# Group norm and a directional convolution on eight cores: loads and stores issued by GpSimd, stack copies by SP

## The chip, the cores and the metric

One Trainium2 chip, eight cores. The batch of 128 images is cut into eight shares of 16; each core runs the same program on its own share and the cores exchange nothing. The metric is the device time of the slowest core in microseconds. The profile shown is that of core 1, the slowest core of the profiled execution. The engines are called by their rows: PE is TensorE (PEld its weight load), DVE is VectorE, ACT is ScalarE, POOL is GpSimd, SP only issues transfers; SPq is SP's own sequence of issues.

## What is computed

An image has 128 channels of 48 x 48 pixels. It is normalised in 32 groups of four channels, goes through depthwise convolutions (32 centre channels with 3 x 3 taps, four groups of 24 channels with five taps along a row, a column and the two diagonals), is mixed across channels by small matrices, and is added to the input:

```python
def reference(x, ...):
    xn = _gn(x)                       # 32 groups, mean and variance over 4 channels x 48 x 48
    yc, yh, yv, yd1, yd2 = ...        # depthwise convolutions of the five parts of xn
    out_cen = mix(cen2cen, yc) + mix(par2cen, yh + yv) + mix(dia2cen, yd1 + yd2)
    od_cen = mix(cen2dir, yc)
    out_dirs = [od_cen + mix(dir2dir, t) for t in (yh, yv, yd1, yd2)]
    return x + jnp.concatenate([out_cen] + out_dirs, axis=1)
```

## The kernel before, in words

**Tiles.** An image stands in SBUF as `images[:, slot, :]`, 128 partitions (channels) of 2304 pixels; there are `XR` = 10 slots. It is worked in `NCH` = 5 chunks of 10, 10, 10, 10 and 8 rows of pixels (480 or 384 columns). With `B` = 16 images there are `T` = 80 chunks, numbered through; "step t" is the step in which TensorE convolves chunk t.

**The way of an image.** SP loads it in two halves (`load(m, h)`, chunks 0 to 2 and 3 to 4). VectorE takes `bn_stats` of each chunk (L520), and a short chain over VectorE, TensorE (`means` L749, `variances` L757) and ScalarE gives scale and bias. ScalarE normalises each chunk twice: to float32 (`xn_piece`, L432, a ring of three pieces) and to float16, the high part (`split`, L438). GpSimd subtracts the two and writes the low part in float16 (`low_part`, L381). There are two `split` buffers.

**The stack.** The convolution contracts over 128 partitions that hold, for each of 32 channels of a group, copies of high and low part. So `split` is copied by DMA into `stacked` (three buffers): copies 0 and 1 from the high part, copy 2 from the low part, each into every fourth partition (`stack_copy`, L269). A copy is cut into three pieces by `PARTS` = (8, 24), (0, 8), (24, 32): the first has 16 destination partitions and 64 rows of 2398 numbers, the other two have 8 partitions and 32 rows each. So an image has nine pieces. Before the change SP issues the three pieces of part 0, GpSimd the six others (`stack_rest`), straight after the last low part of the image. The first two images are stacked differently (`stack_first`, 32 partitions, all by SP), and that stays.

**Behind it.** TensorE convolves a chunk with 36 matmuls (L725, four tiles of 32 columns side by side) into `y_ps`; ScalarE and VectorE turn it into a high and a low float16 part (`y_hi` L454, `y_lo` L612); TensorE mixes channels three steps later (L738), VectorE adds the residual into `images` (L619), and the image is stored in halves (`store(m, h)`).

**What sets the order.** Each engine's order is written out by hand, by steps. Loads stand at step 5m - 22 (first half) and two steps later, VectorE reads them at step 5m - 18; the stores of image m stand at step 5m + 17 and four steps later, fewer steps later for the last images. The stack is written when the chunks of the image are normalised, some seven steps before TensorE starts the image. On SP these all stand in one sequence, and before a load or store SP waits until TensorE has finished the step's predecessor (`begun`); a stack piece waits for the high parts (`hi_made`) or, for copy 2, the low parts (`lo_made`), and for TensorE to be done with the old content of the buffer. TensorE waits at the first chunk of an image for all its pieces (`wait_stacked`), and ScalarE waits for the same before it overwrites a `split` buffer (`place_free`). The last image is stored by chunks from SP.

## Time and profile before

| | |
|---|---|
| median of 3 runs | 238.14 us (234.96 to 241.34) |
| the profiled execution | 238.36 us |
| its span on the slowest core | 236.6 us (the eight cores: 230.1 to 236.6) |
| busy on core 1: TensorE, VectorE, ScalarE, GpSimd | 87%, 72%, 68%, 59% of the span |
| DMA, mean over 16 engines | 68.03 MB, 288 GB/s over the span |
| queue of SP; queue of GpSimd | 54.50 MB, 66.9%; 12.91 MB, 16.3% of the engines' span |
| granted TensorE clock, mean | 0.989 on core 1, 0.984 to 0.996 over the cores |

The span is the time from the first to the last instruction; the rest of the profiled execution's time, 1.8 us, lies outside it. A DMA instruction's own duration in the trace is the time of its issue; the transfer goes on behind it, and "us to landing" is the time from the issue until the data are signalled. "DMA share" is the mean busy share of the core's 16 DMA engines in a stretch; it can come out a little over one in short stretches.

### The profile page before, as it was taken

Reading aid. Unit: us, or ns where it says so; the run is one execution under the profiler, and the core shown is the slowest. Engines: PE = TensorE matmul, PEld = TensorE weight load, DVE = VectorE, ACT = ScalarE, POOL = GpSimd, SP = SyncE. Lnnn points to the kernel's source line nnn. Section 1 sums busy time; section 2 is a strip of 40 time slices with the busy share of each in tenths; the row PEclk is TensorE's granted clock in tenths of the full one; section 3 lists DMA queues with packets and bytes.
Section 4 is the critical chain, followed back from the end, with each engine's and each line's share of the span. In section 5 each row is a group of like instructions: output and inputs, shape, how many; then the busy total and the mean of one; then the engine's idle time right before and its main releaser. Section 6 shows DMA issues by size and latency. Waiting matters only on the chain.

```text
span 236.6 us, 9727 instructions; the slowest of 8 cores (230.1 to 236.6 us)
## 1 busy us (share of the span) xinstructions
PE 206.8 (87%) x4130; PEld 166.0 (70%) x4130; DVE 171.5 (72%) x406; ACT 160.6 (68%) x253; POOL 140.3 (59%) x178
## 2 busy tenths in 40 slices
PE   0097779998899999979979999999999999999990
PEld 0054455896587687757748999979998868998660
DVE  4489788867888777885857878788888755545461
ACT  8152795699577777876767878788888878532320
POOL 9457877769933747565484767675767676620000
PEclk9999997999999999999999999999999999999998
DMA  7899984869778799999989799999996989397424
GB/s 140 269 313 313 294 325 128 269 247 294 272 240 280 281 302 329 337 328 374 266 269 369 270 347 359 346 358 288 386 348 261 372 324 372 118 364 268 202 111 167
DMA packets 21931, 68.03 MB, mean 288 GB/s; under 512 B 6016, under 2 KB 7936, under 8 KB 21888
## 3 DMA queue, kind: packets, MB, share of 16 engines
q1 hardware_dynamic: 15168, 54.50, 66.9%
q0 software_dynamic: 6720, 12.91, 16.3%
q8 instruction: 33, 0.54, 1.0%
q14 instruction: 10, 0.08, 0.1%
HBM read 19.05 MB, written 18.87 MB: 160 GB/s over the span
## 4 chain that ended last, share of the span: by engine, by line
PE 72%; DVE 9%; ACT 7%; issue 4%; DMA 3%; POOL 2%; SPq 1%; DVEq 0%; ACTq 0%; POOLq 0%
PE y_ps L725 53%; PE out_ps L738 17%; ACT split L438 3%; DMA images<-x 3%; DVE piece_stats L520 3%; ACT xn_piece L432 2%; ACT y_sb L454 1%; POOL stacked L269 1%; DVE split L604 1%; DVE y_sb L612 1%; DVE images L619 1%; POOL split L381 1%; SPq L312 1%; PE stat_ps L757 1%; PE stat_ps L749 0%
## 5 line engine op out<-in xcount | busy, mean ns | idle before, releaser
L725 PE MATMUL y_ps<-stacked,conv_w 128*32 128x480 f16 (+1 forms) x2880 | 173.8, 363 | 4.6 <-issue 4.6
L725 PEld LDWEIGHTS y_ps<-stacked,conv_w 128*32 128x32 f16 x2880 | 121.2, 97 | 28.9 <-issue 8.9
L381 POOL TENSOR_TENSOR split<-xn_piece,split 128x480 f16<-128x480 f32 (+1 forms) x75 | 76.8, 1033 | 56.4 <-ACT split L438 54.3
L454 ACT ACTIVATE y_sb<-y_ps,y_scale 128x480 f16<-128x480 f32 (+1 forms) x80 | 51.5, 643 | 53.3 <-PE y_ps L725 53.3
L612 DVE SCALAR_TENSOR_TENSOR y_sb<-y_ps,y_scale,y_sb 128x480 f16<-128x480 f32 (+1 forms) x80 | 55.5, 693 | 43.3 <-ACT y_sb L454 42.7
L738 PE MATMUL out_ps<-y_sb,mix_w 128*32 128x480 f16 (+1 forms) x960 | 74.0, 361 | 0.3 <-issue 0.2
L438 ACT ACTIVATE split<-images,norm_bias,norm_scale 128x480 f16<-128x480 f32 (+1 forms) x80 | 60.1, 761 | 2.7 <-DVE norm_bias L563 2.7
L432 ACT ACTIVATE xn_piece<-images,norm_bias,norm_scale 128x480 f32<-128x480 f32 (+1 forms) x71 | 53.9, 760 | 0.3 <-POOL split L381 0.3
L520 DVE BATCH_NORM_STATS2 piece_stats<-images 128x6 f32<-128x480 f32 (+1 forms) x80 | 49.3, 629 | 5.3 <-DMA images<-x 5.3
L738 PEld LDWEIGHTS out_ps<-y_sb,mix_w 128*32 128x32 f16 x960 | 44.3, 97 | 9.0 <-issue 1.2
L619 DVE SCALAR_TENSOR_TENSOR images<-out_ps,images 128x480 f32<-128x480 f32 (+1 forms) x80 | 49.9, 627 | 0.0
L269 POOL DMA_DIRECT2D stacked<-split x84 | 45.7, 546 | 2.5 <-issue 0.4
L749 PE MATMUL stat_ps<-chan_stats,tables 128*32 128x1 f32 x128 | 5.3, 173 | 16.4 <-DVE chan_stats L524 16.4
L749 PEld LDWEIGHTS stat_ps<-chan_stats,tables 128*32 128x32 f32 x128 | 5.7, 111 | 18.8 <-DMA tables<-tables_in 11.4
L757 PEld LDWEIGHTS stat_ps<-spread,tables 128*32 128x32 f32 x128 | 6.3, 115 | 4.1 <-DVE spread L535 3.3
L765 PE MATMUL out_ps<-stacked 128*96 128x480 f16 x34 | 9.0, 432 | 0.0
L459 ACT ACTIVATE std<-stat_ps,eps 128x1 f32<-128x1 f32 x16 | 4.0, 250 | 6.9 <-PE stat_ps L757 6.9
L360 POOL MEMSET stacked<- 128x5212 uint32 (+1 forms) x2 | 7.7, 3898 | 0.3 <-POOLq L848 0.3
L541 DVE RECIPROCAL newton<-std 128x1 f32<-128x1 f32 x16 | 2.6, 163 | 7.2 <-ACT std L459 7.1
L757 PE MATMUL stat_ps<-spread,tables 128*32 128x1 f32 x128 | 5.5, 174 | 2.6 <-DVE spread L535 2.6
L765 PEld LDWEIGHTS out_ps<-stacked 128*96 128x96 f16 x34 | 4.9, 146 | 3.7 <-issue 1.8
L367 POOL TENSOR_SCALAR images<-images,norm_scale,norm_bias 128x480 f32<-128x480 f32 x2 | 2.3, 1179 | 6.3 <-DVE norm_bias L563 6.3
(40 smaller groups left out, 50.3 us busy)
## 6 DMA issues: line engine op xcount, KB each, us to landing
stacked<-split SPq DMA_DIRECT2D x42, 299.8 KB, 4.2
stacked<-split POOLq DMA_DIRECT2D x84, 149.9 KB, 4.8
images<-x SPq DMA_DIRECT2D x15, 720.0 KB, 7.7
out<-images SPq DMA_DIRECT2D x15, 720.0 KB, 7.4
images<-x SPq DMA_DIRECT2D x16, 432.0 KB, 7.8
out<-images SPq DMA_DIRECT2D x15, 432.0 KB, 7.5
stacked<-split SPq DMA_DIRECT2D x6, 375.0 KB, 4.4
stacked<-split SPq DMA_DIRECT2D x6, 224.5 KB, 3.9
```

What stands on the lines that cost most here:

```text
L269: eng.dma_start(stacked[SLOTS * a + copy:SLOTS * (b - 1) + copy + 1:SLOTS, e, :, BASE:BASE + SPAN], split[SLOTS * a:SLOTS * b, n, copy // ...
L381: nc.gpsimd.tensor_tensor(rows(split[:, m % NR, 1, :], at, ROWS[c]), xn(t).rearrange("p (r w) -> p r w", w=HW), rows(split[:, m % NR, 0, : ...
L432: return nc.scalar.activation(xn(t), pixels(images[:, m % XR, :], c), ACT.Identity, bias=norm_bias[:, m % 4:m % 4 + 1], scale=norm_scale[: ...
L438: nc.scalar.activation(rows(split[:, m % NR, 0, :], ROW0[c] * PITCH, ROWS[c]), px.rearrange("p (r w) -> p r w", w=HW), ACT.Identity, bias= ...
L454: nc.scalar.activation(y_sb[:, t % YS, 0, 0:n], y_ps[:, t % YR, 0:n], ACT.Identity, scale=y_scale[:, 0:1]).then_inc(y_hi_made, 1)
L520: nc.vector.bn_stats(piece_stats[:, m % 2, c, :], pixels(images[:, s, :], c)).then_inc(stats_made, 1)
L612: nc.vector.scalar_tensor_tensor(y_sb[:, t % YS, 1, 0:n], y_ps[:, t % YR, 0:n], y_scale[:, 0:1], y_sb[:, t % YS, 0, 0:n], ALU.mult, ALU.su ...
L619: nc.vector.scalar_tensor_tensor(px, out_ps[:, t % OR, 0:ROWS[c] * HW], 1.0 / Y_SCALE, px, ALU.mult, ALU.add).then_inc(added, 1)
L725: mm = nc.tensor.matmul(y_ps[WIDE * j:WIDE * (j + 1), t % YR, 0:ROWS[c] * HW], conv_w16[:, j, k, :], rows(stacked[:, m % ER, j, :], BASE + ...
L738: mm = nc.tensor.matmul(out_ps[own, t % OR, 0:n], mix_w16[:, w, own], y_sb[:, t % YS, y, 0:n], start=(k == 0), stop=(k == 2))
L757: mm = nc.tensor.matmul(stat_ps[own, 2 * (m % 2) + 1:2 * (m % 2) + 2], group_mean[:, own], spread[:, :], start=True, stop=True)
L765: nc.tensor.matmul(out_ps[0:96, 0, 0:TILES * 120], stacked[:, ER - 1, 0, 0:96], stacked[:, ER - 1, :, 0:120], start=True, stop=True)
```

## The change

The loads from image 5 on and all stores but those of the last image leave SP and are issued by GpSimd, in the same order by step, between its low parts: before the low part of chunk t come the transfers of every step whose normalising has reached t. They no longer wait for `begun`. Their loads signal `later_loaded`, which VectorE waits for instead. In turn GpSimd's `stack_rest` goes, and SP issues all nine pieces of an image, which now share one semaphore. Loads of images 0 to 4, `stack_first` and the last image's stores stay on SP.

```diff
             else:
                 n = m // ER + (1 if m % ER == 2 else 0)
-                eng.wait_ge(stack_loaded[m % ER], 16 * COPIES * n)
-                eng.wait_ge(rest_loaded[m % ER], 16 * 2 * COPIES * n)
+                eng.wait_ge(stack_loaded[m % ER], 16 * len(PARTS) * COPIES * n)
...
-            for t in range(T + STORE_LAG[-1] + STORE_GAP):
+            for t in range(T):
                 for m in range(2, B):
                     if t == normalised_step(m) + 1:
                         for copy in range(COPIES):
-                            stack_copy(sp, m, copy, 0, stack_loaded[m % ER])
-                for m in range(B - 1):
-                    for h in range(2):
-                        if t == NCH * m + 2 + STORE_LAG[m] + STORE_GAP * h:
-                            begun(t)
-                            store(m, h)
-                for m in range(LOADED, B):
-                    for h in range(2):
-                        if t == max(0, NCH * m - LOAD_AHEAD) + 2 * h:
-                            begun(t)
-                            load(m, h)
+                            for part in range(len(PARTS)):
+                                stack_copy(sp, m, copy, part, stack_loaded[m % ER])
...
-            def stack_rest(m):
-                for copy in range(COPIES):
-                    for part in (1, 2):
-                        stack_copy(pool, m, copy, part, rest_loaded[m % ER])
+            def load(m, h):
+                if m == XR - 1:
+                    wait_low(pool, NCH - 1)
+                    pool.wait_ge(first_lo_made, len(VECTOR_LOW))
+                wait(pool, stored[m % XR][h], 16 * (m // XR))
+                pool.dma_start(half(images[:, m % XR, :], h),
+                               half(x_d[m, :, :], h)).then_inc(later_loaded[m % XR][h], 16)
+
+            def store(m, h):
+                pool.wait_ge(added, NCH * m + HALVES[h][1] + 1)
+                pool.dma_start(half(out_d[m, :, :], h), half(images[:, m % XR, :], h)).then_inc(stored[m % XR][h], 16)
...
-            stack_rest(2)
+            step = 0
             for t in range(3 * NCH, T):
+                while normalised(step) <= t:
+                    transfers(step)
+                    step += 1
                 low_part(t)
-                if t % NCH == NCH - 1:
-                    stack_rest(t // NCH)
+            for step in range(step, T + STORE_LAG[-1] + STORE_GAP):
+                transfers(step)
```

How the order moves, at three places. On SP before the change, from the load of image 8's first half to image 9's, around the stack copies of image 5 (`stacked<-split` is a stack piece, destination partitions x 4 x 2398; `images<-x` a load, `out<-images` a store):

```order
L286 DMA images<-x 128x1440 [waits y_made]
L269 DMA stacked<-split 16x4x2398 [waits hi_made,y_made,stack_zeroed2] x2
L269 DMA stacked<-split 16x4x2398 [waits lo_made,y_made,stack_zeroed2]
L286 DMA images<-x 128x864 [waits y_made]
L290 DMA out<-images 128x864 [waits added,y_made]
L290 DMA out<-images 128x1440 [waits added,y_made]
```

On SP after the change, the nine pieces of one image (image 3; every later image has the same rows):

```order
L273 DMA stacked<-split 16x4x2398 [waits hi_made,y_made,stack_zeroed0]
L273 DMA stacked<-split 8x4x2398 [waits hi_made,y_made,stack_zeroed0] x2
L273 DMA stacked<-split 16x4x2398 [waits hi_made,y_made,stack_zeroed0]
L273 DMA stacked<-split 8x4x2398 [waits hi_made,y_made,stack_zeroed0] x2
L273 DMA stacked<-split 16x4x2398 [waits lo_made,y_made,stack_zeroed0]
L273 DMA stacked<-split 8x4x2398 [waits lo_made,y_made,stack_zeroed0] x2
```

Nothing else stands between them and the next image's, so SP goes from one stack to the next.

On GpSimd before the change, from the last low parts of image 2 on (`split<-xn_piece,split` is a low part; 128x8x48 is the fifth chunk of an image):

```order
L381 TENSOR_TENSOR split<-xn_piece,split 128x8x48 [waits hi_made]
L269 DMA stacked<-split 8x4x2398 [waits hi_made,stack_zeroed2] x4
L269 DMA stacked<-split 8x4x2398 [waits lo_made,stack_zeroed2] x2
L381 TENSOR_TENSOR split<-xn_piece,split 128x10x48 [waits hi_made] x4
L381 TENSOR_TENSOR split<-xn_piece,split 128x8x48 [waits hi_made]
```

The same place after the change, where the loads of image 5 and image 6's first half come in:

```order
L359 TENSOR_TENSOR split<-xn_piece,split 128x8x48 [waits hi_made]
L376 DMA images<-x 128x1440
L376 DMA images<-x 128x864
L359 TENSOR_TENSOR split<-xn_piece,split 128x10x48 [waits hi_made] x4
L376 DMA images<-x 128x1440
L359 TENSOR_TENSOR split<-xn_piece,split 128x8x48 [waits hi_made]
```

The loads of image 5 now stand behind all low parts of image 2; before, the first of them stood on SP ahead of that image's stack.

On GpSimd after the change, in the steady part, around the first half of image 9 (`waits first_lo_made,lo_made`), with the stores of images 0 and 1:

```order
L381 DMA out<-images 128x864 [waits added]
L359 TENSOR_TENSOR split<-xn_piece,split 128x10x48 [waits hi_made]
L381 DMA out<-images 128x1440 [waits added]
L359 TENSOR_TENSOR split<-xn_piece,split 128x10x48 [waits hi_made]
L376 DMA images<-x 128x1440 [waits first_lo_made,lo_made]
L359 TENSOR_TENSOR split<-xn_piece,split 128x8x48 [waits hi_made]
```

Where six stack pieces stood together behind an image's low parts, four transfers of 128 partitions now stand one by one between them.

## Rows read from the trace of the kernel before

**Rows 1.** The page: span, busy time of each engine, shares of the chain

```profile
span 236.6 us, 9727 instructions; the slowest of 8 cores (230.1 to 236.6 us)
...
PE 206.8 (87%) x4130; PEld 166.0 (70%) x4130; DVE 171.5 (72%) x406; ACT 160.6 (68%) x253; POOL 140.3 (59%) x178
...
PE 72%; DVE 9%; ACT 7%; issue 4%; DMA 3%; POOL 2%; SPq 1%; DVEq 0%; ACTq 0%; POOLq 0%
```

**Rows 2.** Stretches: us, each engine's busy time, PE clock, DMA share, GB/s

```profile
148.00:160.00 12.00, 12.00 (x257) 9.96 (x252) 9.96 (x25) 9.82 (x17) 8.57 (x13) 1.00 0.97 352
160.00:172.00 12.00, 12.00 (x265) 11.64 (x259) 10.08 (x25) 9.95 (x17) 8.16 (x11) 1.00 0.95 338
```

**Rows 3.** DMA issues: queue, count, KB each, median us to landing

```profile
stacked<-split SPq DMA_DIRECT2D x42, 299.8 KB, 4.2
stacked<-split POOLq DMA_DIRECT2D x84, 149.9 KB, 4.8
images<-x SPq DMA_DIRECT2D x15, 720.0 KB, 7.7
...
images<-x SPq DMA_DIRECT2D x16, 432.0 KB, 7.8
```

**Rows 4.** A short stretch, columns as in rows 2

```profile
53.50:54.00 0.50, 0.50 (x17) 0.49 (x12) 0.50 (x2) 0.50 (x1) 0.50 (x2) 1.00 0.95 393
```

**Rows 5.** SP in order of time: start us, us, queue, line, transfer, count

```profile
33.76 0.57 SPq L286 DMA_DIRECT2D images<-x  x1
...
70.33 0.35 SPq L290 DMA_DIRECT2D out<-images  x1
...
86.26 0.34 SPq L286 DMA_DIRECT2D images<-x  x1
...
143.67 1.83 SPq L269 DMA_DIRECT2D stacked<-split  x3
...
169.78 2.02 SPq L286 DMA_DIRECT2D images<-x  x1
...
179.89 2.78 SPq L269 DMA_DIRECT2D stacked<-split  x3
```

**Rows 6.** GpSimd in order of time, the idle time ahead in brackets

```profile
41.07 3.41 POOL L269 DMA_DIRECT2D stacked<-split  x6
...
88.42 1.08 POOL L381 TENSOR_TENSOR split<-xn_piece,split 128x480 f16<-128x480 f32 x1 [1.47 <-ACT split L438]
90.68 0.89 POOL L381 TENSOR_TENSOR split<-xn_piece,split 128x384 f16<-128x384 f32 x1 [1.18 <-ACT split L438]
91.51 3.42 POOL L269 DMA_DIRECT2D stacked<-split  x6
```

**Rows 7.** Issues of stack pieces: ns min/median/max, first and last start us

```profile
L269 POOL DMA_DIRECT2D stacked<-split x84: 537/537/745, 41.1 to 207.9; - x84
L269 SPq DMA_DIRECT2D stacked<-split x42: 536/542/1692, 40.2 to 205.9; - x42
```

**Rows 8.** Loads of L286 on SP, from issue to landing

```profile
DMA to landing us min/median/max: 5.4/7.7/13.1
```

**Rows 9.** VectorE in order of time: two statistics of loads, one spread

```profile
45.70 0.65 DVE L520 BATCH_NORM_STATS2 piece_stats<-images 128x6 f32<-128x480 f32 x1
46.27 0.26 DVE L535 TENSOR_SCALAR spread<-mean_gap,chan_stats 128x1 f32<-128x1 f32 x1
...
98.47 0.65 DVE L520 BATCH_NORM_STATS2 piece_stats<-images 128x6 f32<-128x480 f32 x1
```

**Rows 10.** TensorE and ScalarE in order of time

```profile
47.23 0.22 PE L757 MATMUL stat_ps<-spread,tables 128*32 128x1 f32 x4
...
48.92 1.79 PE L725 MATMUL y_ps<-stacked,conv_w 128*32 128x384 f16 x36
50.43 0.65 ACT L454 ACTIVATE y_sb<-y_ps,y_scale 128x480 f16<-128x480 f32 x1
...
103.75 1.22 PE L725 MATMUL y_ps<-stacked,conv_w 128*32 128x480 f16 x17
```

More of the change, by code:

```diff
@@ L167, in build @@
         stored = [[sem(f"stored{s}_{h}") for h in range(2)] for s in range(XR)]
+        later_loaded = [[sem(f"later_loaded{s}_{h}") for h in range(2)] for s in range(XR)]
+        last_stored = sem("last_stored")
         gaps_zeroed = sem("gaps_zeroed")
@@ L192, in build @@
         first_stacked = [[sem(f"first_stacked{m}_{h}") for h in range(2)] for m in range(2)]
-        rest_loaded = [sem(f"rest_loaded{s}") for s in range(ER)]
         y_made = sem("y_made")
@@ L257, in mixed_by, with half @@
             return min(T, max(0, t + 1 - MIX_LAG))
+        def half(ap, h):
+            first, last = HALVES[h]
+            return ap[:, ROW0[first] * HW:(ROW0[last] + ROWS[last]) * HW]
         def stack_copy(eng, m, copy, part, done):
@@ L275, in _ @@
         def _(sp):
-            def half(ap, h):
-                first, last = HALVES[h]
-                return ap[:, ROW0[first] * HW:(ROW0[last] + ROWS[last]) * HW]
             def load(m, h):
-                if m == XR - 1:
-                    wait_low(sp, NCH - 1)
-                    sp.wait_ge(first_lo_made, len(VECTOR_LOW))
-                wait(sp, stored[m % XR][h], 16 * (m // XR))
                 sp.dma_start(half(images[:, m % XR, :], h), half(x_d[m, :, :], h)).then_inc(loaded[m % XR][h], 16)
-            def store(m, h):
-                sp.wait_ge(added, NCH * m + HALVES[h][1] + 1)
-                sp.dma_start(half(out_d[m, :, :], h), half(images[:, m % XR, :], h)).then_inc(stored[m % XR][h], 16)
-            def begun(t):
-                wait(sp, y_made, min(t, T))
             def stack_first(m, copy, h):
@@ L347, in _ @@
                 sp.dma_start(pixels(out_d[B - 1, :, :], c),
-                             pixels(images[:, (B - 1) % XR, :], c)).then_inc(stored[(B - 1) % XR][0], 16)
+                             pixels(images[:, (B - 1) % XR, :], c)).then_inc(last_stored, 16)
+            sp.wait_ge(last_stored, 16 * NCH)
             for s in range(XR):
                 for h in range(2):
-                    own = [m for m in range(s, B, XR) if m < B - 1]
-                    sp.wait_ge(stored[s][h], 16 * (len(own) + (NCH if s == (B - 1) % XR and h == 0 else 0)))
+                    sp.wait_ge(stored[s][h], 16 * len([m for m in range(s, B, XR) if m < B - 1]))
         @block.gpsimd
@@ L391, in weight_table, with transfers @@
                                         ALU.mult).then_inc(weights_made, 1)
-            def stack_rest(m):
-                for copy in range(COPIES):
-                    for part in (1, 2):
-                        stack_copy(pool, m, copy, part, rest_loaded[m % ER])
+            def load(m, h):
[8 more added lines that the diff above has]
+                pool.dma_start(half(out_d[m, :, :], h), half(images[:, m % XR, :], h)).then_inc(stored[m % XR][h], 16)
+            def transfers(step):
+                for m in range(B - 1):
+                    for h in range(2):
+                        if step == NCH * m + 2 + STORE_LAG[m] + STORE_GAP * h:
+                            store(m, h)
+                for m in range(LOADED, B):
+                    for h in range(2):
+                        if step == max(0, NCH * m - LOAD_AHEAD) + 2 * h:
+                            load(m, h)
             for e in range(ER):
@@ L518, in stats_piece @@
                 elif c in (HALVES[0][0], HALVES[1][0]):
-                    dve.wait_ge(loaded[s][c // HALVES[1][0]], 16 * len([i for i in range(1, m + 1) if i % XR == s]))
+                    h = c // HALVES[1][0]
+                    if m < LOADED:
+                        dve.wait_ge(loaded[s][h], 16)
+                    else:
+                        dve.wait_ge(later_loaded[s][h], 16 * len([i for i in range(LOADED, m + 1) if i % XR == s]))
                 nc.vector.bn_stats(piece_stats[:, m % 2, c, :], pixels(images[:, s, :], c)).then_inc(stats_made, 1)
```

## The prediction

> **What bounds the kernel now.** I read the page's head first, then the chain of waits, then the busy times in stretches of one image, then the DMA issues, then the timelines of SP, GpSimd, VectorE and TensorE around one image. All of it is core 1, the slowest. TensorE is busy for 87% of the span and holds 72% of the chain that ended last [rows 1]. In the middle of the run it is busy for 12.00 of 12.00 us in both stretches, and there the DMA engines stand at 0.97 and 0.95, mean 0.96 [rows 2]. So there are two limits side by side: TensorE sets the pace, and DMA is 4% short of setting it. The pace is read from SP: the stack copies of image 10 are issued at 143.67 and those of image 13 at 179.89 [rows 5], three images in 36.22 us, 12.07 us each.
>
> What one image moves [rows 3]: a load of 720 + 432 = 1152 KB, a store of the same tile, 1152 KB, three SP stack pieces of 299.8 KB (899.4) and six GpSimd pieces of 149.9 KB (899.4). That is 4102.8 KB, or 262.6 kB for each of 16 engines. The fullest half microsecond that I found without a share over one moved 393 GB/s at a share of 0.95 [rows 4], so an engine that is busy moves 393 / 0.95 / 16 = 25.9 GB/s, and the image costs each engine 10.1 us. Measured it is 0.96 x 12.07 = 11.6 us: crowding stretches the packets by 1.14.
>
> **The change part by part.**
>
> *Loads and stores go from SP to GpSimd.* 22 loads and 30 stores leave SP; the bytes are the same. What GpSimd pays for one is not in the trace. It pays 537 ns (smallest and median) for issuing a stack piece of 8 x 4 = 32 rows [rows 7]; a load or store has 128 rows. Below, it is the same 0.54 us; above, it goes with the rows, 4 x 0.537 = 2.15 us. An image has four such transfers beside its low parts, 4 x 1.08 + 0.89 = 5.2 us ([rows 6]; 0.89 is the short chunk): 7.3 to 13.8 us of work in 12.07. I take the middle, 1.35 us each, 10.6 us: hidden in GpSimd's waits for ScalarE; if the cover is gone, rival 2 prices it. Six stack issues leave (91.51, 3.42 us [rows 6]), which frees nothing that TensorE waits for.
>
> *When the loads start.* A load was let go when TensorE had begun a chunk; now it stands in GpSimd's order behind a low part. Image 5's first half was issued at 33.76 [rows 5]. Now it comes after the last low part of image 2, where the stack pieces of that image now start, at 41.07 [rows 6]. With 5.4 us (smallest) to 7.7 us (median) to landing [rows 8] it lands at 46.5 to 48.8, and VectorE wants it at 45.70: 0.8 to 3.1 us late. Behind that wait on VectorE stands image 4's spread, 46.27 to 46.53 [rows 9], which TensorE takes at 47.23 [rows 10]: 0.7 us of slack. TensorE then has this chunk done by 48.92, but ScalarE fetches it only at 50.43 [rows 10], another 1.5 us. Together 2.2 us of cover: between nothing and 0.9 us, and with the slow end of the issue (2.15 for 0.54) 2.5 us. I take nothing. In the steady run, image 9's first half was issued at 86.26 and lands after the median at 94.0; VectorE reads it at 98.47 [rows 5, 9], 4.5 us to spare. Now it follows the low part that ends at 88.42 + 1.08 = 89.5 [rows 6], which leaves 1.3 us.
>
> *All nine stack pieces on SP.* Image 6's high parts are ready by 90.68; GpSimd then issued its six from 91.51 to 94.93 [rows 6], and the last, plus 4.8 us to landing [rows 3], was there at about 99.2. SP issues a piece in 0.54 us [rows 7], so nine take 4.9 us, from 90.68 to 95.5: the end of the issue stays. TensorE starts image 6 at 103.75 [rows 10]; so the stack has 4.5 us to spare. Neither queue of issues costs anything by itself.
>
> What can cost is which engines carry the pieces. A piece of part 0 has 16 destination partitions, the other two have 8. A GpSimd piece has half the bytes of an SP piece and yet lands later, 4.8 against 4.2 us [rows 3]: that fits pieces that use only eight engines, though it doesn't prove it. As long as such pieces take turns over the two halves, the mean share tells the load of each. No row shows SP issuing one. Bounds: if the pieces from SP are spread evenly, nothing changes (10.1 us bare, 11.6 as measured). If they all take the same eight engines, each of these carries (1152 + 1152 + 899.4) / 16 + 899.4 / 8 = 312.6 KB an image, 320.1 kB, which is 12.4 us bare and 14.1 us with the stretch of 1.14, while the other eight have 205 kB, 7.9 us bare. Both values are over TensorE's 12.07. I take the same eight as the likelier case, because every such piece looks the same to the queue and carries nothing of what the one before it used, and a value between, 13.2 us: the crowding that makes the stretch shrinks when half of the engines idle a third of the time.
>
> The Trainium skill, page "DMA: Bandwidth & Descriptors", section "Why a DMA increments its semaphore by 16 and not by 1", says that the engine count is the largest number up to 16 that divides the slowest dimension of both sides, that a hardware queue uses the lowest-numbered ones, and that GpSimd's queue moves a cursor on. By it the six pieces would all lie on engines 0 to 7 and the sum would be that of the uneven case; no run here shows it yet.
>
> *The sum.* Loads, stores and stacks are together in flight from the first store, 70.33, to the last load, 169.78 [rows 5]: 99.45 us, 8.24 images. Outside it one of the three is missing and even the uneven half fits. Excess (13.2 - 12.07) x 8.24 = 9.3 us (ends: 2.6 and 16.7). Of it the slack of loads and stacks, 1.3 to 4.5 us, is used up once: I take 3. That leaves 6.3 us on TensorE, which then waits at the start of an image, or VectorE in front of its statistics. The profiled execution took 238.36 us with a span of 236.6 us; so 238.4 + 6.3 = **244.7 us**. The median of the runs shown is 238.14, nearly the same.
>
> **The rivals.**
>
> 1. *Nothing changes: 238.4 us.* The pieces are spread evenly on SP as well, or the backlog stays within the slack. For it: the same bytes, the same 16 engines, TensorE at 12.00 of 12.00. Against it: DMA at 0.96 has no room for any unevenness. It holds while the busiest engines need less than 12.07 + 3 / 8.24 = 12.4 us an image. The Trainium skill, same page, section "Issuing engines are not separate DMA queues", says that DMAs of all issuers run on the same 16 engines and that spreading the issue saves only sequencer time; by that alone the change would be worth nothing, as in this rival.
>
> 2. *GpSimd becomes the bound.* From (12.07 - 5.2) / 4 = 1.72 us for a transfer on, low parts come late. At 2.15 us it is 13.8 us an image, 1.7 x 8.24 = 14 us, less some 3 us of slack: 249 us. For it: 128 rows against 32. Against it: nothing shows that the cost goes with the rows.
>
> 3. *Faster.* Stacks no longer queue behind 720 KB transfers, and what keeps core 1 behind the quickest core (236.6 against 230.1 us [rows 1]) is cured: 230.1 + 1.8 = 231.9 us. It decides if these 6.5 us are waits for late transfers in SP's queue. Against it: stack and load have 4.5 us to spare now, so that queueing is not what TensorE waits for.
>
> **How the numbers follow.** Forecast (uneven engines) 0.68, rival 1 0.20, rival 2 0.07, rival 3 0.05. About 2% is what a measurement of this kernel can tell from no change, so slower begins at 243. In the forecast's case that needs a busiest half at (243 - 238.4 + 3) / 8.24 + 12.07 = 13.0 us; of the bounds 12.4 to 14.1 some 0.65 lies above, 0.68 x 0.65 = 0.44. With rival 2 and a little of rival 1 that is 0.53 slower; 0.05 faster; 0.42 the same. The forecast's own range is 238 to 253. The whole range is 236.5 to 253: it leaves out rival 3, the lower edge of rival 1 and the top of the forecast's bounds (16.7 - 1.3 = 15.4, 253.8), under 0.2.
>
> **What would show it.** Right: in the stretch from 70 to 170 us the DMA share *falls* to about (13.2 + 8.4) / 2 / 13.2 = 0.82 while images come every 12.5 us or more; the stack pieces of 149.9 KB take far longer to landing than 4.8 us; TensorE has idle time before an image's first conv, or VectorE waits for images<-x. Wrong, if the share stays at 0.96 with 12.07 us an image (rival 1), if GpSimd's DMA rows are near 2 us and ScalarE waits for low parts (rival 2), or if core spans draw together near 230 us (rival 3). The step on image 5 is right if VectorE waits for its load near 46 us and TensorE's start of image 3 is not later.

## The result, and the profile after

The changed kernel takes 271.93 us (median of 4 runs, 270.63 to 272.98), the kernel before in the same comparison 237.48 us (234.96 to 241.34): a ratio of 1.149, 95% interval 1.137 to 1.160. It is slower, as forecast (244.7), but by 34 us where 6 were expected, and outside the range of 236.5 to 253. Ratios go by the runs in which no die was slowed; medians and ranges have all runs. The page of the changed kernel, core 7: head, busy times, chain of waits.

```profile
span 268.7 us, 9673 instructions; the slowest of 8 cores (256.7 to 268.7 us)
...
PE 217.8 (81%) x4130; PEld 169.4 (63%) x4130; DVE 170.9 (64%) x406; ACT 161.4 (60%) x253; POOL 122.4 (46%) x146
...
PE 39%; DMA 27%; SPq 16%; DVE 7%; ACT 7%; issue 2%; DVEq 0%; ACTq 0%
PE y_ps L728 31%; DMA stacked<-split 24%; SPq L273 15%; PE out_ps L741 8%; ACT split L437 3%; DMA images<-x 3%; DVE piece_stats L523 2%; ACT y_sb L453 2%; ACT xn_piece L431 2%; DVE split L607 1%; DVE y_sb L615 1%; DVE images L622 1%; SPq L299 0%; DVE chan_stats L527 0%; SPq L269 0%
```

Against [rows 1] TensorE's share of the chain falls from 72% to 39%, and the stack takes its place: 24% for its transfers, 15% for their issue by SP. The span is 32.1 us longer. TensorE is idle for 268.7 - 217.8 = 50.9 us of it, where it was 29.8 before: 21.1 us more. The other 11.0 us are busy time, the same 4130 matmuls at a lower clock (a mean of 0.934 on this core, 0.989 on the core shown before). The waits name the stack three times, for TensorE and for ScalarE (us in all, times, the longest):

```profile
PEld y_ps L728 <- DMA stacked<-split: 32.7, 7, 7.5
PE y_ps L728 <- DMA stacked<-split: 29.4, 7, 7.0
ACT xn_piece L431 <- DMA stacked<-split: 24.7, 6, 7.0
```

The stretch from 70 to 170 us, first before, then after (columns as in [rows 2]):

```profile
70.00:170.00 100.00, 95.37 (x2006) 78.43 (x2000) 79.32 (x190) 77.91 (x125) 63.74 (x84) 1.00 0.95 323
```

```profile
70.00:170.00 100.00, 83.89 (x1616) 67.51 (x1612) 64.15 (x151) 63.16 (x101) 45.18 (x56) 0.88 0.79 268
```

The mean DMA share fell from 0.95 to 0.79: over the whole stretch the engines have more room than before, and yet TensorE waits for them. The chain around one stack (start, duration) shows why that is no contradiction:

```profile
111.42 0.61 ACT split L437
112.10 0.58 SPq L273
...
117.78 0.68 SPq L273
118.57 10.92 DMA stacked<-split
129.54 3.79 PE y_ps L728 x31
...
142.59 0.61 ACT split L437
143.27 0.58 SPq L273
```

SP issues nine pieces from 112.10 on, the last at 118.57; the stack is complete at 129.54, 17.4 us after its high parts were ready. From there TensorE convolves, ScalarE normalises the image after next, and at 143.27, 13.7 us later, SP issues the next stack but one. SP's own row has the nine issues in 7.19 us (start, duration, count):

```profile
112.10 7.19 SPq L273 DMA_DIRECT2D stacked<-split  x9
```

While this stack is on its way the engines are nearly full; in these short stretches with SP's pieces alone in flight they are about half full (columns as in [rows 2]):

```profile
112.00:129.50 17.50, 12.81 (x273) 12.21 (x263) 12.94 (x30) 10.57 (x18) 8.08 (x10) 0.94 0.94 302
...
131.50:133.00 1.50, 1.50 (x20) 0.64 (x16) 0.00 (x0) 0.00 (x0) 1.20 (x2) 0.50 0.49 198
163.50:166.50 3.00, 3.00 (x36) 1.14 (x32) 0.00 (x0) 1.00 (x2) 1.58 (x2) 0.50 0.53 214
```

By the queues of the trace's packets, the first row's 302 GB/s are 125 of SP's queue (the stack pieces) and 175 of GpSimd's (loads and stores). So the pieces move at least 198 GB/s in these stretches alone and 125 beside those transfers; by these rates the landing is the longer for them.

From one stack's issue to that of the next but one is a loop of 31.2 us for two images, 15.6 us each, where an image took 12.07 before. In it TensorE's clock falls as well (stretches of two microseconds; the third number from the end is the granted clock):

```profile
128.00:130.00 2.00, 0.46 (x8) 0.23 (x12) 0.00 (x0) 0.43 (x1) 0.00 (x0) 0.50 0.94 372
...
132.00:134.00 2.00, 2.00 (x28) 0.80 (x24) 0.00 (x0) 0.56 (x2) 0.70 (x2) 0.50 0.69 240
134.00:136.00 2.00, 2.00 (x44) 1.18 (x40) 1.83 (x4) 1.45 (x3) 0.46 (x1) 0.96 0.72 257
```

TensorE had stood idle for 4.72 us until 129.54, was then granted half its clock (1.2 of 2.4 GHz) until about 134, and the first 36 matmuls of the image took 3.79 us, the next 2.04. Two images earlier it is the same: 4.36 us idle, then 3.79 us.

```profile
97.96 3.79 PE L728 MATMUL y_ps<-stacked,conv_w 128*32 128x480 f16 x36 [4.36 <-DMA stacked<-split]
...
129.54 3.79 PE L728 MATMUL y_ps<-stacked,conv_w 128*32 128x480 f16 x36 [4.72 <-DMA stacked<-split]
...
134.23 2.04 PE L728 MATMUL y_ps<-stacked,conv_w 128*32 128x480 f16 x36
```

What the issues cost, on GpSimd (loads and stores) and on SP (stack pieces: smallest, median, largest in ns):

```profile
L381 POOL DMA_DIRECT2D out<-images x30 | 16.7, 557 | 23.9 <-DVE images L622 23.9
...
L376 POOL DMA_DIRECT2D images<-x x22 | 12.7, 577 | 0.0
```

```profile
L273 SPq DMA_DIRECT2D stacked<-split x126: 584/683/2032, 40.1 to 242.3; - x126
```

### The profile page after: what moved, and what is told of

Its sections match the earlier page's. It is cut to its first block, busy times and chain, and to the rows that moved or that the text cites. A ratio compares the mean times of both kernels' runs of the same rounds, so it can differ in the third digit from the quotient of the medians.

```text
span 268.7 us, 9673 instructions; the slowest of 8 cores (256.7 to 268.7 us)
## 1 busy us (share of the span) xinstructions
PE 217.8 (81%) x4130; PEld 169.4 (63%) x4130; DVE 170.9 (64%) x406; ACT 161.4 (60%) x253; POOL 122.4 (46%) x146
## 4 chain that ended last, share of the span: by engine, by line
PE 39%; DMA 27%; SPq 16%; DVE 7%; ACT 7%; issue 2%; DVEq 0%; ACTq 0%
PE y_ps L728 31%; DMA stacked<-split 24%; SPq L273 15%; PE out_ps L741 8%; ACT split L437 3%; DMA images<-x 3%; DVE piece_stats L523 2%; ACT y_sb L453 2%; ACT xn_piece L431 2%; DVE split L607 1%; DVE y_sb L615 1%; DVE images L622 1%; SPq L299 0%; DVE chan_stats L527 0%; SPq L269 0%
## 5 line engine op out<-in xcount | busy, mean ns | idle before, releaser
L728 PE MATMUL y_ps<-stacked,conv_w 128*32 128x480 f16 (+1 forms) x2880 | 177.9, 378 | 29.4 <-DMA stacked<-split 29.4
L741 PE MATMUL out_ps<-y_sb,mix_w 128*32 128x480 f16 (+1 forms) x960 | 72.5, 369 | 0.1
L431 ACT ACTIVATE xn_piece<-images,norm_bias,norm_scale 128x480 f32<-128x480 f32 (+1 forms) x71 | 53.9, 761 | 24.8 <-DMA stacked<-split 24.7
L381 POOL DMA_DIRECT2D out<-images x30 | 16.7, 557 | 23.9 <-DVE images L622 23.9
L376 POOL DMA_DIRECT2D images<-x x22 | 12.7, 577 | 0.0
L768 PE MATMUL out_ps<-stacked 128*96 128x480 f16 x34 | 9.9, 466 | 0.0
## 6 DMA issues: line engine op xcount, KB each, us to landing
stacked<-split SPq DMA_DIRECT2D x84, 149.9 KB
```

Of the source, the lines that this page charges most:

```text
L381: pool.dma_start(half(out_d[m, :, :], h), half(images[:, m % XR, :], h)).then_inc(stored[m % XR][h], 16)
L431: return nc.scalar.activation(xn(t), pixels(images[:, m % XR, :], c), ACT.Identity, bias=norm_bias[:, m % 4:m % 4 + 1], scale=norm_scale[: ...
L728: mm = nc.tensor.matmul(y_ps[WIDE * j:WIDE * (j + 1), t % YR, 0:ROWS[c] * HW], conv_w16[:, j, k, :], rows(stacked[:, m % ER, j, :], BASE + ...
L741: mm = nc.tensor.matmul(out_ps[own, t % OR, 0:n], mix_w16[:, w, own], y_sb[:, t % YS, y, 0:n], start=(k == 0), stop=(k == 2))
L768: nc.tensor.matmul(out_ps[0:96, 0, 0:TILES * 120], stacked[:, ER - 1, 0, 0:96], stacked[:, ER - 1, :, 0:120], start=True, stop=True)
```

## The experiments: which part of the change costs

Line numbers in the profile lines are each kernel's own. A diff is against the changed kernel where nothing else is said. Each ratio is against the kernel before on the same chip, with its 95% interval.

**Nine pieces on SP, loads and stores left there.** Against the kernel before, one part of the change only:

```diff
-                            stack_copy(sp, m, copy, 0, stack_loaded[m % ER])
+                            for part in range(len(PARTS)):
+                                stack_copy(sp, m, copy, part, stack_loaded[m % ER])
...
-                if t % NCH == NCH - 1:
-                    stack_rest(t // NCH)
```

> Kernel before, but SP issues all nine pieces of an image in one go; loads and stores stay on SP as before. Theory U: still the same eight engines for six of nine pieces, 4 rows twice as often: the busiest half needs 12.4 to 14.1 us an image and the stack lands late, 252 to 272 us, DMA share near 0.8 between 70 and 170 us. Theories Q and O: GpSimd's queue holds nothing and the loads are let go as before, so 236 to 242 us.

Measured: 248.5 us, 1.047 (1.041 to 1.053). TensorE waits for the stack nine times, 12.1 us in all and never over 2.7 at once; from 70 to 170 us its clock stays at 0.98. This part costs more than the forecast gave to the whole, and a third of what the whole took; it lies between the ranges expected. TensorE now waits at every image: from the start at 122.95 to that at 189.43 five images pass, 13.3 us each, near the 13.2 that the forecast took for the whole change. VectorE's waits for loads, which stand behind the pieces on SP, grow as well, from 5.3 to 15.2 us in all; what each of the two costs was not separated.

```profile
PE y_ps L722 <- DMA stacked<-split: 12.1, 9, 2.7
```

```profile
122.95 2.06 PE L722 MATMUL y_ps<-stacked,conv_w 128*32 128x480 f16 x36 [1.34 <-DMA stacked<-split]
...
189.43 2.06 PE L722 MATMUL y_ps<-stacked,conv_w 128*32 128x480 f16 x36 [0.89 <-DMA stacked<-split]
```

```profile
70.00:170.00 100.00, 88.69 (x1844) 73.55 (x1837) 72.86 (x171) 72.41 (x115) 36.84 (x36) 0.98 0.86 293
```

**Loads and stores on GpSimd, stack pieces as before.** The other part only: SP issues part 0, GpSimd the six others.

```diff
-                            for part in range(len(PARTS)):
-                                stack_copy(sp, m, copy, part, stack_loaded[m % ER])
+                            stack_copy(sp, m, copy, 0, stack_loaded[m % ER])
...
+                if t % NCH == NCH - 1:
+                    stack_rest(t // NCH)
```

> Changed kernel, but the stack is issued as before (three pieces of 16 partitions by SP, six of 8 by GpSimd); only loads and stores move to GpSimd. Theory U: pieces from GpSimd take turns over the halves, 236 to 243 us, DMA share near 0.95. Theory Q: SP's three pieces starve beside loads and stores, 250 to 268 us. Theory O: loads stand behind low parts and behind 3.4 us of stack issues too, VectorE waits for them, 245 to 260 us.

Measured: 246.15 us, 1.038 (1.032 to 1.043). From 70 to 170 us nothing is lost (DMA share 0.93, clock 1.00); the cost lies early, where image 5's load now stands behind both the low parts and the stack issues. VectorE waits 7.5 us for it, and TensorE behind VectorE 6.9:

```profile
DVE piece_stats L532 <- DMA images<-x: 12.1, 4, 7.5
...
PE stat_ps L769 <- DVE spread L547: 9.0, 4, 6.9
```

Both runs cost something, 11 and 9 us by their ratios; the whole change costs 34, so neither part alone is the answer. Nor do the two simply add: in the whole change GpSimd issues no stack pieces, and VectorE's longest wait for a load is 2.2 us.

**The whole change, with whole pieces.** Three pieces of 32 partitions for each stack instead of nine:

```diff
-PARTS = [(8, 24), (0, 8), (24, 32)]
+PARTS = [(0, 32)]
```

> Changed kernel, but each stack copy is one piece of 32 destination partitions (PARTS = [(0, 32)]): three pieces an image on SP instead of nine, loads and stores stay on GpSimd. Theory U (the 8-partition pieces all lie on the same eight engines, so a stack takes 17 us from its first issue to landing, and the two split buffers pass that on to every second image): a stack is back near 10 us, TensorE no longer waits for stacked, 236 to 242 us. Theory Q (the GpSimd queue, which now holds the loads and stores, takes more than its share of each engine from SP's queue): nothing there is changed, TensorE still waits, 258 to 270 us. Theory O (loads and stores come too late because they stand behind low parts on GpSimd): 258 to 270 us as well.

Measured: 238.61 us, 1.003 (0.994 to 1.012). The whole loss is gone with one line, and with it TensorE's waits for the stack (0.6 us in all). So the cut of the stack costs, in this allotment of the queues; the kernel before has the same cut and does not pay for it. From 70 to 170 us this kernel does better than the one before:

```profile
70.00:170.00 100.00, 98.32 (x2081) 87.89 (x2076) 82.24 (x194) 80.90 (x130) 57.59 (x72) 1.00 0.91 332
```

**Whole pieces, all stacks on GpSimd, loads and stores on SP.** Against the kernel before:

```diff
-PARTS = [(8, 24), (0, 8), (24, 32)]
+PARTS = [(0, 32)]
...
-                            stack_copy(sp, m, copy, 0, stack_loaded[m % ER])
...
-                    for part in (1, 2):
-                        stack_copy(pool, m, copy, part, rest_loaded[m % ER])
+                    stack_copy(pool, m, copy, 0, rest_loaded[m % ER])
```

> The other way round: kernel before with loads and stores on SP, and all stack copies on GpSimd, each as one piece of 32 partitions (three an image); each queue holds one kind of transfer. Theory U: even engines, 234 to 240 us. Theory Q: the stack is on the queue that is favoured, 232 to 238 us. Theory O: loads as before, 234 to 240 us.

Measured: 239.99 us, 1.012 (1.005 to 1.019). With whole pieces it hardly matters which queue has which kind of transfer.

**Whole pieces, everything on SP.** Against the first of these runs:

```diff
-PARTS = [(8, 24), (0, 8), (24, 32)]
+PARTS = [(0, 32)]
```

> Every transfer on SP, loads and stores where the kernel before had them, and three whole pieces of 32 partitions per later stack; GpSimd issues no transfer. Theory 'uneven engines': with all engines used alike one queue is enough, and the time is that of the kernel before within 1.5%, 235 to 240 us. Rival 'one queue is too few': a single hardware queue can't carry 4103 KB in 12 us, the DMA share in the middle stays below 0.88 and the time is near the 248.5 us that nine pieces on SP took.

Measured: 237.74 us, 0.9935 (0.988 to 0.999). One queue is enough; the DMA share from 70 to 170 us is 0.94. Unlike with nine pieces, moving loads and stores to GpSimd makes no difference here (0.9935 and 1.003).

## The experiments: which property of the pieces

**Nine pieces cut by columns.** Same nine issues and bytes as the change, 32 partitions in each piece:

```diff
-PARTS = [(8, 24), (0, 8), (24, 32)]
+CUTS = (0, 2, 3, 4)
...
-                          split[SLOTS * a:SLOTS * b, n, copy // 2, 0:SPAN]).then_inc(done, 16)
+                          split[:, n, copy // 2, a:b]).then_inc(done, 16)
```

> The change with the nine pieces of each later stack cut by columns (a half and two quarters of every partition's span) instead of by partitions: the same nine issues by SP and the same bytes, but each piece goes to 32 partitions. Theory 'uneven engines': the eight-partition pieces, which keep half of the DMA engines idle, are the necessary cause; with 32 partitions in each piece nine issues do no harm, and the time is that of three whole pieces on SP, 238.6 us, at most 242. Rival 'issue time': nine issues take SP 7 to 8 us, and the last piece lands that much later whatever engines carry it; then 248 to 260 us.

Measured: 245.93 us, 1.034 (1.019 to 1.048). Between the two theories: against whole pieces (238.61) nine issues, with the shorter rows that this cut has, cost some 7 us; the shape of the pieces costs the other 26.

**All nine pieces on GpSimd, loads and stores on SP.** Against the kernel before:

```diff
-                            stack_copy(sp, m, copy, 0, stack_loaded[m % ER])
...
-                    for part in (1, 2):
+                    for part in range(len(PARTS)):
                         stack_copy(pool, m, copy, part, rest_loaded[m % ER])
```

> The kernel before, but with all nine pieces of each later stack issued by GpSimd and none by SP; loads and stores stay on SP. Theory 'uneven engines': it is SP's hardware queue that gives an eight-partition piece always to the same eight engines, while GpSimd's queue spread them over all sixteen in the kernel before; so nine on GpSimd are spread too: DMA share above 0.9 in the middle of the span, 238 to 244 us (GpSimd is 5 us per image busier with issuing). Rival 'small pieces': pieces of eight partitions are slow on any queue; then at least the 248.5 us that nine pieces on SP took with loads and stores on SP.

Measured: 244.66 us, 1.034 (1.025 to 1.042), a little over the 244 expected. On GpSimd's queue the same narrow pieces keep every engine busy; a stretch in which nothing else is in flight:

```profile
123.75:127.50 3.75, 3.75 (x60) 1.72 (x56) 0.28 (x1) 1.64 (x3) 2.75 (x5) 0.70 1.01 367
```

**Six pieces of 16 partitions.** No piece of eight is left:

```diff
-PARTS = [(8, 24), (0, 8), (24, 32)]
+PARTS = [(0, 16), (16, 32)]
```

> The change with each later stack copy cut into two pieces of 16 destination partitions, six issues by SP per image, where it was cut into 16, 8 and 8. Theory 'uneven engines': with 16 partitions each piece uses all sixteen DMA engines, and of the 33 us at most the part that the number of issues costs is left: 238 to 243 us (three pieces 238.6, nine even ones cut by columns 245.9). Rival 'number of pieces': the time goes by the pieces, and six of them take two thirds of what nine take, 260 us.

Measured: 262.31 us, 1.106 (1.094 to 1.119): a miss, and the most telling run. 260 us is what the rival had by the number of pieces; the next run shows that it is not the number. Nor can idle engines be the whole cause, since here all are busy and move little:

```profile
70.00:170.00 100.00, 87.91 (x1788) 68.81 (x1777) 71.36 (x169) 70.59 (x113) 49.88 (x62) 0.98 0.98 290
```

**Six pieces of the same size, cut by columns.**

```diff
-PARTS = [(8, 24), (0, 8), (24, 32)]
+CUTS = (0, 2, 4)
...
-                          split[SLOTS * a:SLOTS * b, n, copy // 2, 0:SPAN]).then_inc(done, 16)
+                          split[:, n, copy // 2, a:b]).then_inc(done, 16)
```

> The change with each later stack copy cut into two halves by columns: six issues by SP per image of the same size as the six pieces of 16 partitions (which gave 262.3 us), but each piece goes to 32 destination partitions. Theory 'narrow pieces': what costs is that a piece stays within half of the partitions; alone in the queue, pieces of 16 partitions moved about 255 GB/s with all sixteen engines busy, whole ones 386. Then six halves by columns run like whole ones: 238 to 242 us. Rival 'number of pieces': six issues cost what they cost however they are cut: 255 to 262 us.

Measured: 241.96 us, 1.020 (1.009 to 1.031). Number and size are those of the six pieces above, and 20 us are gone. Stretches in which, by the queues of the trace's packets, practically only stack pieces are in flight, for whole pieces, six by columns, six by partitions, and the change (the last two numbers are DMA share and GB/s):

```profile
85.25:88.00 2.75, 2.75 (x69) 2.72 (x64) 2.31 (x6) 2.01 (x3) 1.81 (x3) 1.00 1.04 415
```

```profile
82.25:84.25 2.00, 2.00 (x55) 2.00 (x49) 1.59 (x5) 1.87 (x3) 1.08 (x3) 1.00 1.00 386
```

```profile
73.75:77.00 3.25, 3.25 (x80) 3.25 (x74) 2.81 (x8) 2.26 (x5) 1.63 (x2) 1.00 1.02 275
...
129.25:131.25 2.00, 2.00 (x46) 1.98 (x40) 1.95 (x4) 1.53 (x3) 1.02 (x2) 1.00 0.99 242
```

```profile
71.00:71.50 0.50, 0.50 (x16) 0.43 (x12) 0.39 (x1) 0.00 (x0) 0.45 (x1) 1.00 0.53 211
71.75:72.75 1.00, 1.00 (x27) 0.87 (x21) 0.55 (x1) 1.00 (x3) 0.89 (x2) 1.00 0.94 319
73.00:73.75 0.75, 0.75 (x22) 0.73 (x16) 0.75 (x2) 0.52 (x1) 0.14 (x1) 1.00 0.58 230
```

Pieces over all partitions move 386 to 415 GB/s. Pieces (0, 16) and (16, 32) keep all engines busy and move 242 to 275. The change alternates: 0.53 x 16 = 8.5 engines and some 220 GB/s, then 15 engines and 319, then 9.3 engines again. That fits pieces of eight partitions following each other on SP's queue, with a piece (8, 24) between them; the trace does not name the piece of a packet. A piece (8, 24) has 16 partitions too, but from the middle, and by this reading moves more than the halves do.

The Trainium skill, page "SBUF — State Buffer", section "Door 1: The DMA port swizzle (why `[64,N]` ≈ `[32,N]`)", says that a transfer's rate goes by how many of 16 ports its partitions reach, and that partitions 0 to 63 reach eight, for at most about 218 GB/s. Piece (0, 16) reads just these 64 rows of `split`, piece (8, 24) rows 32 to 95, which by that page of the Trainium skill reach all ports. The rows agree in kind, while 242 to 275 GB/s, in stretches where pieces of both halves follow each other, lie above that figure for one half. That a piece's place and not its width decides was not tried by itself. By the Trainium skill, page "DMA: Bandwidth & Descriptors", section "Why a DMA increments its semaphore by 16 and not by 1", a piece of eight partitions runs on eight engines, on a hardware queue the lowest-numbered ones. The shares of 0.53 and 0.58 agree with some eight of sixteen; no row shows which eight.

**Twelve small pieces, spread.** Every fourth source partition to all 32 destination partitions, 149.9 KB each:

```diff
-PARTS = [(8, 24), (0, 8), (24, 32)]
+PARTS = [0, 1, 2, 3]
...
-                          split[SLOTS * a:SLOTS * b, n, copy // 2, 0:SPAN]).then_inc(done, 16)
+                          split[k:P - SLOTS + k + 1:SLOTS, n, copy // 2, 0:SPAN]).then_inc(done, 16)
```

> The change with each later stack copy cut by slots: four pieces per copy, twelve issues by SP per image, each of 149.9 KB (as the eight-partition pieces), from every fourth source partition to 32 destination partitions. Theory 'narrow pieces': these pieces are small but spread over all partitions, so they move like whole ones, and only the time that SP takes for twelve issues (about 7.5 us, as for nine) remains: 240 to 248 us, near the 245.9 us of nine pieces cut by columns. Rival 'number and size of pieces': twelve are worse than nine, 262 us or more.

Measured: 248.34 us, 1.049 (1.039 to 1.060). Small pieces as such don't do it: with more issues than the change it is 24 us shorter. With wide pieces the ratios are 1.003, 1.020, 1.034 and 1.049 for three, six, nine and twelve issues an image: half a per cent for each further piece. Since the cut differs as well, that is a trend and not a measurement of the issue alone.

## The experiments: why 34 us and not 10

**A third split buffer.** In the change ScalarE waits 24.7 us until a stack has left `split`.

```diff
-NR, ER = 2, 3
+NR, ER = 3, 3
```

> The change with one edit: three split buffers per core where there were two, so that ScalarE may begin the image after next without waiting for the stack of this one to land. Theory 'loop': the change's +33 us is made by a loop over two images: a stack lands 17.4 us after its high parts are ready, ScalarE and TensorE both wait for it, and the next five chunks take 13.7 us, 31.2 us for two images; with a third buffer ScalarE no longer waits (its 24.7 us of waits on stacked go below 5), the pace falls to about the 13.2 us that the eight overloaded DMA engines need, and the time to 245 to 252 us. Rival 'plain bandwidth': the eight engines that carry the small pieces are simply full at 15.6 us per image; then a third buffer changes nothing and the time stays at 268 to 273 us.

Measured: 271.68 us, 1.146 (1.134 to 1.158): nothing, as "plain bandwidth" had it. But its trace speaks against that reading: ScalarE no longer waits for the stack, and waits 24.6 us longer for the convolution instead. First the change, then this run:

```profile
ACT y_sb L453 <- PE y_ps L728: 62.8, 72, 7.7
```

```profile
ACT y_sb L453 <- PE y_ps L728: 87.4, 71, 11.0
PEld y_ps L728 <- DMA stacked<-split: 35.2, 9, 9.0
```

```profile
149.21 0.78 ACT L437 ACTIVATE split<-images,norm_bias,norm_scale 128x480 f16<-128x480 f32 x1
157.32 0.66 ACT L453 ACTIVATE y_sb<-y_ps,y_scale 128x480 f16<-128x480 f32 x1 [7.34 <-PE y_ps L728]
```

In ScalarE's order the last chunk of image m + 2 is normalised right behind the fourth convolved chunk of image m (a lead of 11 chunks). So the loop closes through that order too: one of its two links was taken away, and by this reading the other held.

**The third buffer and one image more of lead.**

```diff
-            return NORMALISED[t] if t < len(NORMALISED) else min(T, t + NORM_AHEAD)
+            return NORMALISED[t] if t < len(NORMALISED) else min(T, t + NORM_AHEAD + min(5, (t - 14) // 3))
...
-            return MEASURED[t] if t < len(MEASURED) else min(T, t + STATS_AHEAD)
+            return MEASURED[t] if t < len(MEASURED) else min(T, t + STATS_AHEAD + min(5, (t - 12) // 3))
...
-                        if step == max(0, NCH * m - LOAD_AHEAD) + 2 * h:
+                        if step == max(0, NCH * m - LOAD_AHEAD - min(5, max(0, m - 5))) + 2 * h:
```

> The change with three split buffers, and with the normalisation led by up to five chunks (one image) more ahead of the convolution than the 11 chunks it had; statistics and loads are led by as much. Theory 'loop through ScalarE's order': with 11 chunks of lead the last chunk of image m+2 is normalised right behind the fourth chunk of image m's convolution, so two images can't take less than a stack's landing (17.4 us) plus 13.7 us; a third split buffer alone left that order as it was and changed nothing (271.7 us). With an image more of lead the same loop spans three images, (17.4 + 13.7 + 12) / 3 = 14.4 us or less per image, TensorE's waits on stacked fall from about 30 us to below 15, its clock stays near 1, and the time is 245 to 255 us. Rival 'plain bandwidth': the eight engines that carry the small pieces are full at 15.6 us per image; then the time stays at 265 to 273 us.

Measured: 251.96 us, 1.061 (1.052 to 1.070): 20 us come back with every piece and every queue as in the change, and TensorE's waits for the stack fall from 29.4 to 12.0 us. From 110 to 210 us, once the lead is there, first the change, then the third buffer alone, then both:

```profile
110.00:210.00 100.00, 85.74 (x1682) 70.86 (x1676) 66.76 (x160) 65.96 (x105) 46.52 (x58) 0.90 0.79 271
```

```profile
110.00:210.00 100.00, 83.16 (x1648) 67.52 (x1642) 64.62 (x153) 63.90 (x102) 45.75 (x58) 0.91 0.76 267
```

```profile
110.00:210.00 100.00, 95.68 (x2022) 85.44 (x2018) 74.21 (x173) 79.03 (x127) 56.99 (x71) 1.00 0.90 317
```

An image is 256 matmuls (34 of the 4130 stand ahead of the first), so 1682 in 100 us are 15.2 us an image and 2022 are 12.7; the kernel before has 2062 there, 12.4. The same narrow pieces can keep nearly the pace of before, so no engine is full at 15.6 us an image. Most of what the change lost is time in a loop with a long landing in it, and not room on the engines over the whole stretch.

## The experiments: image 5's load

**Whole pieces, and image 5 loaded by SP at about 34 us, as before.**

```diff
-PARTS = [(8, 24), (0, 8), (24, 32)]
+PARTS = [(0, 32)]
...
-LOADED = 5
+LOADED = 6
...
+            for h in range(2):
+                load(5, h)
```

> Three whole pieces of 32 partitions per later stack on SP, loads and stores on GpSimd (238.6 us as it stands), and one edit more: image 5 too is loaded by SP, right behind the last piece of image 1's stack, at about 34 us, where the kernel before issued it. Theory 'late image 5': the change's load of image 5 behind GpSimd's low parts at 41 us costs the 4.4 us that VectorE's late statistics hold TensorE there; without it 234 to 235 us, under the kernel before by about 4 us. Rival: the wait is absorbed by slack further on, and the time stays at 238 to 239 us.

Measured: 236.59 us, 0.992 (0.985 to 0.999). Without this edit VectorE waits 4.54 us for image 5 in the same place, and TensorE's weight load 4.4 for VectorE's `spread`; with it VectorE's longest wait for a load is 2.9, that of the weight load for `spread` 1.1. The lines are those without it.

```profile
49.84 0.66 DVE L523 BATCH_NORM_STATS2 piece_stats<-images 128x6 f32<-128x480 f32 x1 [4.54 <-DMA images<-x]
```

```profile
PEld stat_ps L760 <- DVE spread L538: 7.4, 5, 4.4
```

The intervals with and without (0.994 to 1.012) overlap, so the gain of about 1% is likely and not settled.

**The same edit on the change itself.**

```diff
-LOADED = 5
+LOADED = 6
...
+            for h in range(2):
+                load(5, h)
```

> The change with one edit: image 5 too is loaded by SP, right behind the last piece of image 1's stack, at about 34 us instead of 41 us behind GpSimd's low parts; all pieces stay as they are. Theory 'late image 5 costs by itself': its 2 us of waits on VectorE and the idle time of TensorE behind them go, 2 to 4 us of the 271.9 us, 268 to 270 us. Rival 'absorbed': TensorE is late for the stacks there anyway, and the time stays at 270.5 to 273 us.

Measured: 269.41 us (268.39 to 275.44), against 271.93 (270.63 to 272.98). The two runs that count, 268.39 and 270.15, lie below all four of the change. That fits the 2 to 4 us of the theory, but with two runs, on another chip, it is not settled; the late load is a small part of the 34 us.

## Why the prediction was right in direction and wrong in size

- **The eight engines (the step that the forecast rested on): right as far as the rows go.** Pieces of eight partitions on SP's queue keep about eight engines busy, and the DMA share fell to 0.79 (0.82 was named); that they are always the same eight no row shows. What it missed: that a piece can be slow with all sixteen engines busy, as the six pieces of 16 show.
- **The sum: the step that failed.** It priced the change as capacity, 13.2 us for the fuller half against 12.07 (ends 12.4 and 14.1), less 3 us of slack "used up once". Measured are about 15.6 us an image in the change. With more lead the same pieces need 12.7, and with loads and stores on SP 13.3, both inside the bounds, so the capacity term was not too small. What stood in place of it: the stack lands 17.4 us after its high parts instead of about 8.5 (90.68 to 99.2, as the prediction read it), and that landing is part of a loop of two images, 17.44 + 13.73 = 31.17 us. What that exceeds two images' 24.14 us by, 7.0 us, is paid again with every second image. The 8.24 images of the sum are 4.1 such rounds: 29 us, not 6.3. The other 5 of the 34 us were not taken apart.
- **Not in the sum at all: the clock.** After its waits of 4.36 and 4.72 us TensorE ran the first chunk at half clock, which lies within the 13.7 us; over the span its busy time grew by 11.0 us. With nine pieces and all loads on SP no wait was over 2.7 us and the clock from 70 to 170 us was 0.98, against 0.88 in the change. That is likely part of why the same pieces cost 11 us there and 34 here; another part is likely the landing beside GpSimd's transfers, with 125 GB/s for SP's pieces where they have 198 and more alone. No run separates the two.
- **SP's issue: mis-sized.** 0.54 us a piece gave 4.9 us and "the end of the issue stays"; nine pieces take 7.19 us, at a median of 683 ns and with gaps between them. The issue ends 2.3 us later, within the loop.
- **GpSimd's issue: the lower bound held.** 0.557 and 0.577 us for 128 rows, where 0.537 was read for 32; the value taken, 1.35, was too high. GpSimd is busy for 46% of the span, so rival 2 (249 us) falls.
- **Image 5: late as worked out, its cover smaller.** It was to be 0.8 to 3.1 us late on VectorE; in the change it is 2.04. That it costs nothing isn't borne out: with whole pieces the wait is 4.54 us and reaches TensorE, and the loading edit seems to be worth 1%, there and on the change.
- **Rival 1 (nothing changes)** had the rule that all queues share the same engines. For wide pieces the runs agree (0.9935, 1.003, 1.012 for three allotments of the queues). For pieces cut by partitions they don't: stretches with SP's pieces alone in flight have a share of 0.49 to 0.58 at 198 to 230 GB/s, one with the same pieces from GpSimd has 1.01 at 367. In time that is 1.047 for all nine on SP against 1.034 on GpSimd, and a part of the 1.047 can be SP's issue. The Trainium skill states in "DMA: Bandwidth & Descriptors", section "Issuing engines are not separate DMA queues", that spreading the issue saves only the sequencer's time; for narrow pieces these rows decide against that.
- **Rival 3 (faster)** did not come.

Open is why pieces by partitions do well when SP and GpSimd share them, as before. That GpSimd's queue lets pieces of different partitions run side by side fits its 367 GB/s with all nine pieces, but no run took it apart.

Two versions come out under both kernels, by less than 1%: everything on SP with whole pieces (0.9935), and whole pieces on SP with loads and stores on GpSimd and image 5 early (0.992); both intervals end at 0.999.

## What to carry to other kernels

When SP's queue carries a transfer between SBUF tiles in pieces, try cutting it along its columns and not into blocks of neighbouring partitions: here six halves by columns cost 2%, six by such blocks 11%. Before pricing a later landing as capacity, follow what the landing releases: if it comes back to the same transfer some images on, the period is landing plus the way back, and slack is used up in every round. When a buffer is added and nothing changes, look whether another link of the same loop, here ScalarE's written order, took over the wait.

## What the runs showed that was not expected

- All sixteen engines at a share of 0.99 to 1.02 can move 242 to 275 GB/s, where 386 to 415 were moved at 1.00 to 1.04: a busy share is no measure of room.
- Narrow pieces of SP's queue moved 198 GB/s and more alone and 125 beside GpSimd's loads and stores.
- GpSimd issues a transfer of 128 rows in 0.557 to 0.577 us, hardly more than the 0.537 us for 32 rows.
- An issue by SP took a median of 683 ns with the pieces of the change and 533 ns with whole ones.
